# Attention block with conditioned layer norm, one core: weights loaded into the place of their low halves, and a new order for rows 1 and 2

## What was changed

The ring is gone. Each weight chunk is loaded raw (f32) into the memory that its low half will take; ScalarE copies the high half out of it, and VectorE subtracts in place. Loads therefore wait for no split, and chunk 0 to 10 are issued in one run. `kv` moves from place 2 to place 7 of the chunks. All low halves are made by VectorE. `exps`, `split_y_hi`, `split_y_lo` and the first `load_res` no longer wait for splits. On ScalarE and VectorE what follows the first chunks is reordered for rows 0 to 2, and one slot is written out with an order of its own.

```diff
-        CHUNKS = ([("kd", k) for k in range(0, KC, per)] + [("kv", 0)] + [("q", k) for k in range(KC)]
-                  + [("o", k) for k in range(KC)])
-        POOLS = [("o", 1), ("o", 3)]
+        CHUNKS = ([("kd", k) for k in range(0, KC, per)] + [("q", k) for k in range(5)] + [("kv", 0)]
+                  + [("q", k) for k in range(5, KC)] + [("o", k) for k in range(KC)])
+        def raw_of(chunk):
+            return place_of(chunk, {"kd": wkd_raw, "kv": wkv_raw, "q": wq_raw, "o": wo_raw}, 1)
...
 (sync)
-                if n >= RING:
-                    sp.wait_ge(*split_done(CHUNKS[n - RING]))
-                sp.dma_start(ring[:, ring_slot(CHUNKS[n]), :], src).then_inc(chunk_loaded[n % RING], 16)
+                sp.dma_start(raw_of(CHUNKS[n]), src).then_inc(chunk_loaded[n], 16)
-            load_chunks(0, 4)
+            load_chunks(0, 10)
+            spread_x(1)
             sp.wait_ge(mod_ready, 2)
             sp.dma_start(mod_dram, mod_all[:, :, :]).then_inc(mod_stored, 16)
-            load_chunk(5)
-            spread_x(1)
-            load_chunks(6, 8)
             load_x(2)
-            load_chunk(9)
+            load_chunks(11, 12)
             spread_ckv(0)
-            load_chunks(10, 11)
             load_mod(2)
-            load_chunk(12)
+            load_chunks(13, 14)
             spread_k(0)
-            load_chunks(13, 15)
             spread_q(0, 0)
...
 (scalar)
             split_chunks_hi(17, 18)
             split_qt_hi(1, 0)
+            split_ckvt_hi(2)
             split_y_hi(0, 0)
+            exps(1, 0)
+            split_qt_hi(1, 1)
+            exps(1, 1)
+            exps(1, 2)
+            split_y_hi(0, 1)
+            exps(1, 3)
...
-            for i in range(4, 6):
-                slot(i, i % 2)
+            slot(5, 1)
...
 (vector)
             split_kt_lo(0)
+            split_chunk_lo(12)
             square_q(0, 1)
             split_chunk_lo(13)
             modulate_upper(2)
-            split_chunk_lo(15)
             maxima(0, 0)
             maxima(0, 1)
             turn_k(1)
+            split_chunk_lo(14)
...
             split_kt_lo(1)
+            square_q(1, 1)
+            square_p(0, 1)
             split_chunk_lo(17)
             split_chunk_lo(18)
             normalise(3)
-            square_q(1, 1)
-            square_p(0, 1)
             square_x(3)
+            maxima(1, 0)
+            split_y_lo(0, 0)
             row_stats(4)
             halves_counted(4)
-            maxima(1, 0)
+            maxima(1, 1)
             aggregate(4)
-            split_y_lo(0, 0)
+            invert(1, 0)
+            maxima(1, 2)
...
 (gpsimd)
-            split_chunk_lo(12)
             split_qt_lo(0, 0)
             split_ckvt_lo(1)
-            split_chunk_lo(14)
```

More of the change, by code:

```diff
@@ L17 @@
 LN_EPS = 1e-5
-RING = 5
 SQ = 32
@@ L47, in sems @@
             return [sem(f"{name}{k}") for k in range(n)]
+        with ExitStack() as early:
+            wq_raw = early.enter_context(nc.sbuf_tensor("wq_raw", [P, PARTS, KC, C], F32))
         wq = sb("wq", [P, PARTS, KC, C], F32R)
@@ L51, in adaln_gqa_attention @@
             ada_w = early.enter_context(nc.sbuf_tensor("ada_w", [P, ADA, C], F32))
+        with ExitStack() as early:
+            wo_raw = early.enter_context(nc.sbuf_tensor("wo_raw", [P, PARTS, KC, C], F32))
         wo = sb("wo", [P, PARTS, KC, C], F32R)
+        with ExitStack() as early:
+            wkd_raw = early.enter_context(nc.sbuf_tensor("wkd_raw", [P, PARTS, KC, LATENT], F32))
         wkd = sb("wkd", [P, PARTS, KC, LATENT], F32R)
+        with ExitStack() as early:
+            wkv_raw = early.enter_context(nc.sbuf_tensor("wkv_raw", [P, PARTS, KL, 2 * LATENT], F32))
         wkv = sb("wkv", [P, PARTS, KL, 2 * LATENT], F32R)
@@ L88, in adaln_gqa_attention @@
         inv_sums = sb("inv_sums", [P, KV * PER_KV])
-        with ExitStack() as early:
-            ring = early.enter_context(nc.sbuf_tensor("ring", [P, RING, C], F32))
         pa = sb("pa", [P, 2, PER_KV, P])
@@ L122, in adaln_gqa_attention @@
         ada_loaded = sems("ada_loaded", KC)
-        chunk_loaded = sems("chunk_loaded", RING)
+        chunk_loaded = sems("chunk_loaded", 2 * KC + 3)
         ident_zero = sem("ident_zero")
@@ L134, in adaln_gqa_attention @@
         lo_split = sem("lo_split")
-        pool_split = sem("pool_split")
         x_loaded = sem("x_loaded")
@@ L191, in adaln_gqa_attention, with place_of, half_of @@
         per = C // LATENT
-        CHUNKS = ([("kd", k) for k in range(0, KC, per)] + [("kv", 0)] + [("q", k) for k in range(KC)]
-                  + [("o", k) for k in range(KC)])
-        POOLS = [("o", 1), ("o", 3)]
-        LOWS = [c for c in CHUNKS if c not in POOLS]
+        CHUNKS = ([("kd", k) for k in range(0, KC, per)] + [("q", k) for k in range(5)] + [("kv", 0)]
+                  + [("q", k) for k in range(5, KC)] + [("o", k) for k in range(KC)])
         def split_done(chunk):
[L198 to L208, removed]
+            return lo_split, CHUNKS.index(chunk) + 1
+        def place_of(chunk, tensors, part):
             kind, k = chunk
             if kind == "kd":
-                return lambda part: wkd[:, part, k:k + per, :].rearrange("p k n -> p (k n)")
+                return tensors[kind][:, part, k:k + per, :].rearrange("p k n -> p (k n)")
             if kind == "kv":
-                return lambda part: wkv[:, part, :, :].rearrange("p k n -> p (k n)")
-            weight = wq if kind == "q" else wo
-            return lambda part: weight[:, part, k, :]
+                return tensors[kind][:, part, :, :].rearrange("p k n -> p (k n)")
+            return tensors[kind][:, part, k, :]
+        def raw_of(chunk):
+            return place_of(chunk, {"kd": wkd_raw, "kv": wkv_raw, "q": wq_raw, "o": wo_raw}, 1)
+        def half_of(chunk, high):
+            return place_of(chunk, {"kd": wkd, "kv": wkv, "q": wq, "o": wo}, 1 - high)
         def live(b):
@@ L300, in load_res @@
                         sp.wait_ge(out_stored, 32 * b)
-                    else:
-                        sp.wait_ge(*split_done(("o", KC - 1)))
                     sp.dma_start(res[:, :], x[bass.ds(b, 1), :, :].rearrange("a t c -> (a t) c")).then_inc(res_loaded, 16)
@@ L353, in _ @@
             spread_x(2)
-            load_chunks(16, 17)
             load_x(3)
             spread_q(0, 1)
-            load_chunk(18)
+            load_chunks(15, 16)
             spread_k(1)
+            load_chunks(17, 18)
             spread_q(1, 0)
@@ L491, in out_product @@
                     if not again(b) and n == 0 and half == 0:
-                        pe.wait_ge(*split_done(POOLS[-1]))
-                        pe.wait_ge(*split_done(LOWS[-1]))
+                        pe.wait_ge(*split_done(CHUNKS[-1]))
                     if half == 0:
@@ L562, in split_hi @@
             def split_hi(chunk):
[L563 to L566, removed]
+                act.wait_ge(chunk_loaded[CHUNKS.index(chunk)], 16)
+                act.activation(half_of(chunk, 1), raw_of(chunk), ACT.Copy).then_inc(hi_split, 1)
             def modulate_lower(b):
@@ L622, in exps @@
                         act.wait_ge(pv_done[p], 2 * b)
-                    else:
-                        act.wait_ge(*split_done(CHUNKS[3 * RING - 1 + p]))
                     for r in range(4):
@@ L637, in split_y_hi @@
                         act.wait_ge(out_done[1], b)
-                    else:
-                        act.wait_ge(*split_done(CHUNKS[3 * RING + 1]))
                     act.activation(yt[:, 0, p, :, :].rearrange("p j (i b) -> p i j b", b=SQ),
@@ L652, in _ @@
                            ).then_inc(h_lower_hi, 1)
-            split_chunks_hi(2, 6)
+            split_chunks_hi(2, 7)
             modulate_lower(1)
-            split_chunks_hi(7, 8)
+            split_chunks_hi(8, 9)
             split_ckvt_hi(0)
-            split_chunks_hi(9, 10)
+            split_chunks_hi(10, 11)
             copy_v(0, 0)
-            split_chunks_hi(11, 12)
+            split_chunks_hi(12, 12)
             act.wait_ge(kt_zeroed, 1)
@@ L663, in _ @@
             split_qt_hi(0, 0)
+            split_ckvt_hi(1)
             split_chunks_hi(14, 14)
-            split_ckvt_hi(1)
-            split_chunks_hi(15, 15)
             modulate_lower(2)
@@ L670, in _ @@
             exps(0, 1)
+            split_chunks_hi(15, 15)
+            copy_v(1, 1)
             split_chunks_hi(16, 16)
-            copy_v(1, 1)
             exps(0, 2)
@@ L677, in _ @@
             split_qt_hi(1, 0)
+            split_ckvt_hi(2)
             split_y_hi(0, 0)
+            exps(1, 0)
[4 more added lines that the diff above has]
+            exps(1, 3)
+            modulate_lower(3)
+            split_kt_hi(2)
+            copy_v(2, 0)
+            split_qt_hi(2, 0)
+            split_y_hi(1, 0)
             def slot(i, parity):
@@ L853, in split_y_lo @@
                     dve.wait_ge(y_hi[p], b + 1)
-                    if not again(b):
```

(60 more changed lines are left out.)

## The program it belongs to

```python
# x: (64, 128, 1024) f32, t_emb: (64, 1024)
proj = t_emb @ W_ada.T + b_ada
scale, shift = proj[:, :C], proj[:, C:]
h = (x - mu) * rsqrt(var + LN_EPS)
h = h * (1.0 + scale[:, None, :]) + shift[:, None, :]
q = heads16(h @ Wq.T);  c_kv = h @ Wkd.T            # latent 256
k = heads4(c_kv @ Wku.T);  v = heads4(c_kv @ Wvu.T) # head size 64
q = q * cos + rotate_half(q) * sin                  # k likewise
attn = softmax(q @ k.T / 8)                         # 4 query heads share one k, v head
y = attn @ v
return x + y @ Wo.T
```

## The kernel as it stood

| what | value |
|---|---|
| time, median of 3 (lowest to highest) | 2108.24 us (2107.18 to 2109.17) |
| the profiled execution: time, span | 2106.71 us, 2104.9 us |
| TensorE busy (PE) | 2046.5 us, 97% of the span |
| VectorE, GpSimd, ScalarE busy | 65%, 46%, 40% |
| granted TensorE clock, mean | 0.989 |
| granted clock in 40:60, 60:80, 80:100, 100:120, 120:140 us | 0.89, 0.88, 0.87, 0.65, 0.93 |
| PE busy in the same five stretches of 20 us | 17.17, 13.07, 17.25, 5.18, 20.00 us |
| first product of the output projection, starts at | 124.62 us |
| the same stage one row later | 156.07 us |
| moves of row 2's ckvt, issued by SyncE | 99.33 us, for 2.51 us |
| moves of row 1's second half of q, issued | 104.98 us, for 2.48 us |
| P.V of row 0, first half, on PE | 102.79 us, for 1.08 us |

### Profiler output for the unedited kernel

How to read it: one execution, slowest core, us unless ns; L and a number is a source line. 1 busy time by engine, 2 the same in 40 slices (tenths; PEclk the granted TensorE clock), 3 DMA queues, 4 the chain that set the end, 5 groups by cost and what they waited for, 6 DMA issues and landing times.

```text
span 2104.9 us, 33864 instructions
## 1 busy us (share of the span) xinstructions
PE 2046.5 (97%) x10184; PEld 1633.9 (78%) x10184; DVE 1364.6 (65%) x2456; ACT 839.6 (40%) x2837; POOL 967.0 (46%) x779
## 2 busy tenths in 40 slices
PE   6779999999999999999999999999999999999998
PEld 3658888888788788788788788788788788788775
DVE  5856666666666666666666666666666666666653
ACT  2433433443443443443443343343343343343342
POOL 1634454454444444444444444445445445445432
PEclk8989999999999999999999999999999999999999
DMA  9444454454454454454454454454454454454443
GB/s 348 126 120 113 126 137 112 125 137 114 124 137 115 123 138 114 124 139 114 123 140 114 122 142 114 120 143 114 120 142 118 118 139 120 118 138 121 114 110 90
DMA packets 308323, 271.80 MB, mean 129 GB/s; under 512 B 107856, under 2 KB 271824, under 8 KB 307280
## 3 DMA queue, kind: packets, MB, share of 16 engines
q1 hardware_dynamic: 308304, 271.58, 48.7%
HBM read 86.37 MB, written 34.08 MB: 57 GB/s over the span
## 4 chain that ended last, share of the span: by engine, by line
PE 95%; DVE 2%; DMA 1%; SPq 1%; POOL 1%; issue 0%; ACT 0%; DVEq 0%; ACTq 0%; POOLq 0%
PE bank_g L398 17%; PE bank_a L398 17%; PE bank_h L398 16%; PE bank_b L398 16%; PE bank_c L398 14%; PE bank_h L486 3%; PE bank_g L486 3%; PE bank_a L470 2%; PE bank_e L470 2%; PE bank_d L470 2%; PE bank_f L470 2%; DMA ada_w<-in_w_ada 1%; SPq L241 1%; DMA xs<-in_x 0%; DMA q_raw<-qsq 0%
## 5 line engine op out<-in xcount | busy, mean ns | idle before, releaser
L1054 POOL TENSOR_TENSOR q_nat<-q_nat,turned 128x512 f32<-128x512 f32 x128 | 206.8, 1616 | 635.5 <-DVE turned L773 635.5
L398 PE MATMUL bank_g<-wo,yt 128*128 128x512 f32 x1536 | 379.6, 396 | 0.0
L398 PE MATMUL bank_h<-wo,yt 128*128 128x512 f32 x1536 | 372.4, 391 | 0.0
L398 PEld LDWEIGHTS bank_g<-wo,yt 128*128 128x128 f32 x1536 | 283.9, 188 | 110.4 <-issue 51.9
L398 PE MATMUL bank_b<-wq,ht 128*128 128x512 f32 x1536 | 361.9, 390 | 3.6 <-DVE turned L773 3.6
L398 PE MATMUL bank_a<-wq,ht 128*128 128x512 f32 x1536 | 360.3, 389 | 4.6 <-DVE wq L885 2.8
L398 PEld LDWEIGHTS bank_a<-wq,ht 128*128 128x128 f32 x1536 | 288.5, 188 | 66.4 <-DVE wq L885 3.7
L398 PEld LDWEIGHTS bank_b<-wq,ht 128*128 128x128 f32 x1536 | 284.2, 188 | 60.7 <-issue 4.0
L398 PEld LDWEIGHTS bank_h<-wo,yt 128*128 128x128 f32 x1536 | 284.3, 188 | 59.4 <-issue 1.6
L614 ACT ACTIVATE qt<-q_raw 128x512 fp32r<-128x512 f32 x128 | 144.6, 1130 | 443.0 <-DMA q_raw<-qsq 443.0
L398 PEld LDWEIGHTS bank_c<-wkd,ht 128*128 128x128 f32 x1536 | 191.2, 194 | 59.6 <-issue 49.5
(11 more groups left out here) (102 smaller groups left out, 2924.7 us busy)
## 6 DMA issues: line engine op xcount, KB each, us to landing
xs<-in_x SPq DMA_DIRECT2D x64, 512.0 KB, 3.9
xt<-xsq SPq DMA_DIRECT2D x256, 128.0 KB, 2.8
q_raw<-qsq SPq DMA_DIRECT2D x512, 64.0 KB, 2.1
pa<-psq SPq DMA_DIRECT2D x256, 128.0 KB, 2.6
pb<-psq SPq DMA_DIRECT2D x256, 128.0 KB, 2.7
res<-in_x SPq DMA_DIRECT2D x64, 512.0 KB, 3.5
out_y<-res SPq DMA_DIRECT2D x128, 256.0 KB, 2.8
ada_w<-in_w_ada SPq DMA_DIRECT2D x8, 1024.0 KB, 11.6
```

The lines of the kernel that those rows point to most:

```text
L398: mm = pe.matmul(bank_ap, stationary(s, k), moving(m, k), start=(k == n_k[0] and (s, m) == PASSES[0]), stop=(k == n_k[1] and (s, m) == PAS ...
L1054: pool.tensor_tensor(q_nat[:, :], q_nat[:, :], turned[:, :], ALU.add).then_inc(q_added[n], 1)
```

## Forecast, written ahead of the run

PE, busy 97% of the span, was taken as the bound, with its loop unchanged, so only the first 125 us could move. The largest wait's 9.5 us plus the loads' 5.5 us made 15 us: 2093 us, range 2088 to 2100.

## Measured

Faster: a run takes 0.58% less time than it did.

| what | before | after |
|---|---|---|
| time, median | 2108.01 us | 2095.20 us (2094.67 to 2096.42) |
| ratio, 95% interval | | 0.9942 (0.9926 to 0.9958) |
| the profiled execution: time, span | 2106.71, 2104.9 us | 2094.81, 2093.0 us |
| P.V of row 0, first half, ends on PE | 103.87 us | 99.78 us |
| first output product starts | 124.62 us | 111.32 us |

The kernel is 12.8 us faster; the interval of the ratio stands for 8.9 to 15.6 us. One row of the loop still takes 31.47 us (142.79 less 111.32), so the gain lies in the opening. There 4.1 us are won up to the end of row 0's first P.V (the product of the softmax weights with v), and 9.2 us between that and the first output product (a stretch of 20.75 us before, 11.54 us after).

The account below looks back on a forecast made before the run.

Parts of the forecast that it names:

- The largest wait: Opening, PE: row 2's kv product waits 14.8 us for ckvt; the new lists leave about 5 us and save 9.5 us.
- The loads: Opening, ahead of the largest wait: loads that wait for no ring slot and quieter q_raw moves save 5.5 us more.
- the wait of 2.8 us for wq: Opening, PE: loads that wait for no ring slot remove this wait, 2.8 us.
- the 3.6 us ahead of scores(0, 0): Opening, PE: q_raw's move falls from 4.85 to about 2 us, so most of this 3.6 us wait goes.
- The clock: Granted clock of 0.65 in 100:120 should rise, worth 1 us or so; part is lost again to new small waits.
- PE has no gaps from the first output product on: From 124.62 us on PE has no gaps, a row takes 31.45 us, and the change leaves that loop alone.
- VectorE's two extra low halves: Two low halves moved to VectorE cost it about 2.5 us, in a stretch where other engines lead.
- The strongest way to the other side: Eleven loads ahead of x(1) and two more VectorE splits delay row 1 by 8 us: about 2111 us; slower: 0.03.

## Review

### Why the prediction was right, and where it was off

**Main cause of the outcome.** The kernel became 12.8 us faster (2108.01 to 2095.20 us) mainly because VectorE now makes the maxima of row 1's first scores ahead of the statistics of row 4, which have to wait for a load of x; ScalarE's exponentials, and behind them in its list the copy of q's second half, then run 12.7 us earlier (103.30 against 116.02 us). The new order alone took the kernel before from 2107.15 to 2098.59 us (8.6 us), and there the exponentials ran 8.7 us earlier (107.35 us). Moving nothing but those maxima and one low half of y took it to 2101.01 us (6.1 us). Everything else in the change, without the new order, gave 2104.61 us (2.5 us).

**The largest wait, 9.5 us forecast: right.** The prediction said that row 2's kv product waits 14.8 us in truth for the maxima, that the new lists would let it start 1 us behind P.V of row 0, and that about 5 us would be left ahead of row 1's second scores, because the exponentials, and behind them the copy of q, stand behind two weight splits. In the trace after it starts behind P.V without a gap, 6.1 us are left ahead of the scores, and the stretch from P.V to the first output product fell by 9.2 us. Of these 8.8 us are the wait. The other 0.4 us are the products in the stretch: the kv product took 1.66 us ahead of the gap where it had taken 2.93 us behind it, and part of that came back on the scores, which are now the first behind the gap (1.65 and 1.48 us against 1.48 and 0.99 us). With the ckvt copy alone moved ahead the time did not change (2107.09 us): the named product ran freely and 14.3 us stood in front of the next one. With q's copy put ahead of the exponentials those 6.1 us became 2.5 us, so it was the position in ScalarE's list that held them.

**The loads, 5.5 us forecast: the step that failed.** The prediction took the wait of 2.8 us for wq and most of the 3.6 us ahead of scores(0, 0) as gains that add. Both waits did vanish, but the trace after has P.V of row 0 ending only 4.1 us sooner. All of the change but the order gave 2.5 us (ratio 0.9986, interval 1.1 to 5.1 us): its trace has P.V 3.5 us sooner and the first output product 3.0 us sooner, and gives 1.6 us back at the end, where the last row's q product took 7.29 us instead of 5.71 us.

The gain for wq was given back at once. The q products of row 0 start their last three matmuls at 56.64 us instead of 59.46 us, 2.8 us sooner. Of that 0.9 us do not come from the wait: the first q product already started at 43.45 us instead of 44.38 us. A new wait of 1.3 us for ckvt took part of what the wait for wq gave. But row 1's ckv product, next on PE, started at 59.71 us instead of 60.14 us:

```profile
59.71 3.37 PE L389 MATMUL bank_c<-wkd,ht 128*128 128x256 f32 x24 [2.23 <-ACT v L580]
```

It waits for v, and v for turn_k(0), which came at 58.34 us, no earlier than before (58.37 us). That stands on VectorE behind the statistics of row 2 and the split of weight chunk 10. That split waited for ScalarE's copy, and that for the copy of ckvt ahead of it, as the timelines of ScalarE and VectorE after show:

```profile
51.75 0.42 ACT L572 ACTIVATE ckvt<-ckvt 128x256 fp32r<-128x256 f32 x1 [3.28 <-DMA ckvt<-ksq]
52.07 1.04 ACT L554 ACTIVATE wq<-wq_raw 128x1024 fp32r<-128x1024 f32 x1
```

```profile
53.15 1.23 DVE L878 TENSOR_TENSOR wq<-wq_raw,wq 128x1024 fp32r<-128x1024 f32 x1 [2.03 <-ACT wq L554]
```

ckvt's four small moves took 4.6 us each to land amid the loads of weights and x, and ScalarE copied it at 51.75 us, as late as before (51.61 us). With two of those loads put behind them they took 2.2 us, and row 1's ckv product came 1.8 to 2.1 us sooner, counted from the products of row 0 ahead of it. So that landing, which the change left as it was, held back about 2 us. Behind it VectorE's own work is the next limit: in the trace with the two loads behind ckvt's moves it had 0.66 us of idle time between 45.10 us and turn_k(0) at 57.67 us.

The 3.6 us ahead of scores(0, 0) did go: the moves of q_raw took 2.1 us to land after (median), 4.9 us before. But the q product ahead of them started only 0.7 us earlier (66.12 against 66.80 us) and lasted 7.25 instead of 5.69 us, half of it at the lower clock, so scores(0, 0) started 2.8 us sooner (73.21 against 76.05 us). The size of that wait was also no constant of the kernel before: with the ring kept and only the lists behind this place changed, three traces have 2.3, 0.6 and 1.9 us there, the last two behind a q product of 7.3 us.

**The clock.** A rise of the granted clock in 100:120 from 0.65, worth 1 us or so, was forecast; it is 0.83 after. What it is worth by itself is not shown. The products between P.V and the first output product took 0.4 us less in all. At the end of the kernel some was lost: the last row's q product took 7.30 us after, 5.71 us before, behind the same wait of 1.78 us. So the first output product is 13.3 us earlier in the trace, and the span 11.9 us shorter. The prediction also said that PE has no gaps from the first output product on. That holds for the loop; in the last rows PE has three waits of about 9 us in all, before and after alike, so the sum doesn't change.

**VectorE's two extra low halves.** The forecast was that they cost nothing where other engines lead. No run put them back alone, so that stays open. Whatever they cost is inside the 2.5 us that all of the change but the order gave.

**The strongest way to the other side**, x of row 1 eight microseconds late behind eleven loads, did not come. ScalarE began to modulate row 1 at 44.92 us, at 46.44 us before. The last of the eleven loads was issued by 29.3 us and the moves of row 1's x at 38.16 us (38.01 us before). They did take longer to land, 5.2 against 3.0 us (median). But before, ScalarE had to copy a weight chunk first, and the load of that chunk, issued only at 40.72 us, let the copy start at 45.48 us.

### What to carry to other kernels

- A wait names the last arrival, not the instruction that holds the stage. On an engine that runs its list in order, follow the releaser's own list back to the first entry that waited for something from outside (here statistics for a load of x). Moving the named copy alone gained nothing that can be measured, moving what stood behind the load 6.1 us.
- Waits of one stage are not terms of a sum. Ask for each what the next product on the engine needs, and by when. Here the last q products of row 0 came 2.8 us sooner and the product behind them 0.4 us. With q's copy moved ahead of the exponentials, 3.6 us taken out of one wait came back as 2.9 us of another and a slower product.
- Small moves that other engines wait for should be issued ahead of bulk loads that nobody needs yet: here that halved their time to land, from 4.6 to 2.2 us. Whether the kernel's time fell with it is not shown (2095.20 and 2093.82 us; the intervals of the two ratios overlap).

### What the runs showed of the hardware

**The granted clock after a short wait is not the same every time.** Row 1's q product on bank_b followed a wait of 2.8 us before and 3.0 us after, and took 5.69 and 7.25 us. The small difference of the waits is not the reason: behind the same 2.81 us it took 5.72 us in the trace of the kernel with the order alone, 7.33 us in that with the ckvt copy alone moved and 7.31 us in that with the maxima moved. Busy time of each engine in stretches of it, before and then after:

```profile
66.80:72.50 5.70, 5.68 (x24) 4.39 (x24) 5.66 (x5) 1.29 (x2) 4.56 (x2) 1.00 0.90 262
```

```profile
66.10:69.70 3.60, 3.58 (x9) 2.88 (x10) 3.55 (x5) 1.99 (x2) 1.23 (x1) 0.54 0.36 79
69.70:73.20 3.50, 3.50 (x17) 2.87 (x16) 3.50 (x3) 1.37 (x2) 3.46 (x2) 1.00 0.64 136
```

The clock, the third figure from the end of a row, is 1.00 (2.4 GHz) all through before, and 0.54 in the first half after, close to the lower level (1.2 GHz), then 1.00. The last row's q product shows the same again: behind 1.78 us of idle it took 5.71 us before and 7.30 us after. Each such fall costs about 1.6 us, so single traces of one kernel can differ by that much at one place. The Trainium skill, "TensorE: Matmul & The Clock Gate", section "What's actually happening", says that the number of matmuls at the lower clock at the start of a kernel varies from run to run. These traces show the like in the middle of a kernel, behind a wait of PE.

**VectorE and GpSimd slow each other.** GpSimd's low half of qt took 1.51 us at 105.87 us, when VectorE ran no subtraction, and 2.56 us when a weight split of 1.23 us had just begun on VectorE. The other way round, a split took 2.16 us that began 0.2 us behind an addition on GpSimd. The timelines of GpSimd and, under it, of VectorE, all from the trace after:

```profile
66.05 1.28 POOL L1074 TENSOR_TENSOR q_nat<-q_nat,turned 128x512 f32<-128x512 f32 x1 [2.68 <-DVE turned L768]
69.74 2.56 POOL L1062 TENSOR_TENSOR qt<-q_raw,qt 128x512 fp32r<-128x512 f32 x1 [2.41 <-ACT qt L602]
...
105.87 1.51 POOL L1062 TENSOR_TENSOR qt<-q_raw,qt 128x512 fp32r<-128x512 f32 x1 [6.27 <-ACT qt L602]
```

```profile
66.26 2.16 DVE L878 TENSOR_TENSOR wo<-wo_raw,wo 128x1024 fp32r<-128x1024 f32 x1
...
69.63 1.23 DVE L878 TENSOR_TENSOR wo<-wo_raw,wo 128x1024 fp32r<-128x1024 f32 x1
```

The Trainium skill, "SBUF — State Buffer", section "SBUF: two separate sides", says that a VectorE operation with two SBUF inputs and a GpSimd operation that reads SBUF exclude each other for a whole instruction. The trace agrees: the 1.05 us that GpSimd took longer are about what was left of the split when it began (1.12 us), and the 0.93 us that the other split took longer are about what was left of the addition (1.07 us). Where a weight split sits on VectorE thus also decides how long a GpSimd step on the path takes.
